# A fourth MoE's second layer: fp32 products with the activations stationary, in place of fp16 high and low halves

**Profiler page.** The page is one execution under the profiler, slowest core; times in us unless marked ns, Lnnn a source line. Parts: engine busy times, 40 slices in busy tenths (PEclk is TensorE's granted clock), DMA queues, the critical chain, the costliest instruction groups (busy, mean ns, idle before and its releaser), DMA issues.

```text
span 440.8 us, 8998 instructions
## 1 busy us (share of the span) xinstructions
PE 356.3 (81%) x3356; PEld 204.3 (46%) x3356; DVE 375.1 (85%) x1287; ACT 212.7 (48%) x396; POOL 118.7 (27%) x126
## 2 busy tenths in 40 slices
PE   7879988869987477999999988903699597089994
PEld 3347443435775333666666655601344231046663
DVE  3987788899997688799999997788866978788997
ACT  2483455224103224888887764400355343039993
POOL 4000020100000000888888770000000017404442
PEclk9998999989999688999999999965799885589998
DMA  8900000000000000000000000000000001000000
GB/s 325 405 8 1 0 3 0 4 1 1 0 0 1 1 0 1 1 3 4 1 1 3 2 2 1 2 0 0 1 1 0 2 3 26 20 1 1 14 15 24
DMA packets 2938, 9.73 MB, mean 22 GB/s; under 512 B 592, under 2 KB 1232, under 8 KB 2768
## 3 DMA queue, kind: packets, MB, share of 16 engines
q1 hardware_dynamic: 1376, 5.23, 3.1%
q10 hardware_dynamic: 1008, 3.42, 1.9%
q0 software_dynamic: 512, 0.53, 0.5%
HBM read 8.63 MB, written 0.52 MB: 21 GB/s over the span
## 4 chain that ended last, share of the span: by engine, by line
PE 30%; DVE 22%; issue 4%; ACT 2%; POOL 1%; DMA 1%; DVEq 0%; ACTq 0%
PE bank L1481 8%; PE bank L1482 7%; PE bank L1512 6%; DVE both L964 6%; PE bank L1418 2%; DVE hx L1348 2%; DVE rs L1326 2%; PE bank L1878 2%; PE bank L1876 2%; DVE rs L1346 2%; POOL kvx_mem L389 1%; PE bank L1538 1%; DVE bst L677 1%; DVE xn L700 1%; DVE xn L702 1%
## 5 line engine op out<-in xcount | busy, mean ns | idle before, releaser
L361 POOL TENSOR_TENSOR kvx_mem<-kvx_mem 128x512 f16<-128x512 f32 x64 | 74.2, 1163 | 100.1 <-ACT kvx_mem L496 100.1
L1418 PE MATMUL bank<-xs 128*128 128x512 f16 x185 | 52.1, 442 | 37.1 <-DVE bst L677 35.7
L1512 PE MATMUL bank<-w_high,kvx_mem 128*128 128x64 f16 x768 | 60.0, 193 | 4.5 <-POOL kvx_mem L361 1.8
L1512 PEld LDWEIGHTS bank<-w_high,kvx_mem 128*128 128x128 f16 x768 | 52.6, 98 | 16.6 <-POOL kvx_mem L371 3.4
L1512 PE MATMUL bank<-w_low,kvx_mem 128*128 128x64 f16 x768 | 59.8, 193 | 0.0
L1481 PE MATMUL bank<-xs,w_high 128*128 128x512 f16 x128 | 50.1, 391 | 3.3 <-DVE kvx_mem L1018 2.7
L1512 PEld LDWEIGHTS bank<-w_low,kvx_mem 128*128 128x128 f16 x768 | 49.2, 98 | 7.3
L1418 PEld LDWEIGHTS bank<-xs 128*128 128x128 f16 x185 | 19.9, 111 | 66.1 <-DVE bst L677 37.4
L1482 PE MATMUL bank<-xs,w_low 128*128 128x512 f16 x128 | 50.0, 391 | 0.0
L1018 DVE SCALAR_TENSOR_TENSOR kvx_mem<-kvx_mem,bank 128x512 f32<-128x512 f32 x64 | 43.6, 683 | 4.9 <-ACT kvx_mem L491 3.9
L491 ACT ACTIVATE kvx_mem<-bank 128x512 f32<-128x512 f32 x64 | 38.1, 596 | 19.0 <-PE bank L1482 18.9
(11 more groups left out here) (359 smaller groups left out, 746.8 us busy)
## 6 DMA issues: line engine op xcount, KB each, us to landing
kvx_mem<-in_m SPq DMA_DIRECT2D x1, 2560.0 KB, 13.7
pack_l<-in_l ACTq DMA_DIRECT2D x1, 898.5 KB, 18.7
kvx_mem<-in_m SPq DMA_DIRECT2D x1, 768.0 KB, 18.6
pack_c<-in_c ACTq DMA_DIRECT2D x1, 648.0 KB, 5.8
pack_l<-in_l SPq DMA_DIRECT2D x1, 586.5 KB, 15.5
pack_x<-in_x SPq DMA_DIRECT2D x1, 512.0 KB, 5.5
pack_half<-in_half ACTq DMA_DIRECT2D x1, 512.0 KB, 7.8
pack_c<-in_c ACTq DMA_DIRECT2D x1, 512.0 KB, 14.1
```

The source lines that it names most:

```text
L361: nc.gpsimd.tensor_tensor(gl[:, n % DEPTH, :], gw[:, n % DEPTH, :], gh[:, n % DEPTH, :], ALU.subtract).then_inc(S["unit_low_pool"], 1)
L1418: T.matmul(bank[unused][:, :], xs[:, 0:P], xs[:, 0:512], start=True, stop=True)
L1512: mm = T.matmul(out_bank[:, at + 64 * t:at + 64 * t + 64], part[:, n % DEPTH, P * t:P * t + P], w[f"w2_{m}"][:, 64 * un:64 * un + 64], sta ...
```

**Timings so far.**

| what | value |
|---|---|
| span of the profiled execution | 440.8 us |
| PE busy, whole span | 356.3 us (81%) |
| DVE busy, whole span | 375.1 us (85%) |
| ACT / GpSimd busy, whole span | 212.7 us (48%) / 118.7 us (27%) |
| from 415 to 420 us, in the fourth MoE: PE / DVE / ACT / GpSimd busy, of 5.00 us | 4.75 / 4.79 / 5.00 / 2.32 us |
| granted PE clock in that stretch | 1.00 |
| first bias product of the second layer | starts at 398.59 us |
| last add of the fourth MoE on DVE | ends at 438.60 us |
| from the adds of one unit to those of the next but one, steady state | 2.33 us |

**Task.**

```python
    def _L3_ffn_ref(x, gate_w, gate_b, W1, b1, W2, b2):   # D = 64, H = 128, E = 8
        logits = xf @ gate_w + gate_b
        probs = jax.nn.softmax(logits, axis=-1)
        top2_vals, top2_idx = jax.lax.top_k(probs, 2)
        cw = jnp.zeros((N, Ee), dtype=xf.dtype).at[jnp.arange(N)[:, None], top2_idx].add(top2_vals)

        def step(acc, params):
            w1, bb1, w2, bb2, we = params
            h = jax.nn.gelu(xf @ w1 + bb1, approximate=False)
            y = h @ w2 + bb2
            return (acc + we[:, None] * y, None)
        out, _ = jax.lax.scan(step, jnp.zeros_like(xf), (W1, b1, W2, b2, cw.T))
...
    t = t + _L3_ffn_ref(_ln_t(t), L3_ffn_gate_w, L3_ffn_gate_b, L3_ffn_W1, L3_ffn_b1, L3_ffn_W2, L3_ffn_b2)
```

**Patch.** The second layer of the fourth MoE multiplies the fp32 activations (stationary) by fp32 weights: four products a unit, no halves of activations or weights. The second GELU result, both subtractions and the splitting of `w2_3` go. GpSimd instead scales `w2_3` by 64 once, early in the kernel, as the bias in the same bank is scaled; `w2_3` moves from the staged pack `m3` to the pack `w2`, which stays in place.

```diff
-    "w2": [("w2_0", P, 256), ("w2_2", P, 256)],
+    "w2": [("w2_0", P, 256), ("w2_2", P, 256), ("w2_3", P, 512)],
...
-    "m3": [("w1_3", P, 1024), ("w2_3", P, 512)],
+    "m3": [("w1_3", P, 1024)],
...
-            def plain_lows():
-
-                pool.wait_ge(S["routed"], 1)
-                for k in range(chunks * units[3]):
-                    if low_on_pool(3, k):
-                        n = first_unit[3] + k
-                        pool.wait_ge(S["unit_high"], added_before(3) + k + 1)
-                        nc.gpsimd.tensor_tensor(gl[:, n % DEPTH, :], g[:, n % DEPTH, :], gh[:, n % DEPTH, :],
-                                                ALU.subtract).then_inc(S["unit_low_pool"], 1)
-
+            pool.wait_ge(loaded["w2"], 16)
+            nc.gpsimd.tensor_scalar(K["w2_3"], K["w2_3"], WSCALE, 1.0, ALU.mult, ALU.mult)\
+                .then_inc(S["plain_scaled"], 1)
...
-                        for dst, done in ((g, "act_out"), (gh, "unit_high")):
-                            nc.scalar.activation(dst[:, n % DEPTH, :], bank[k % 4][:, :], ACT.Gelu,
-                                                 bias=K["b1_3"][:, k % units[m]:k % units[m] + 1],
-                                                 scale=1 / WSCALE).then_inc(S[done], 1)
+                        nc.scalar.activation(g[:, n % DEPTH, :], bank[k % 4][:, :], ACT.Gelu,
+                                             bias=K["b1_3"][:, k % units[m]:k % units[m] + 1],
+                                             scale=1 / WSCALE).then_inc(S["act_out"], 1)
...
             def plain_units(m):
-                N, n0 = chunks * units[m], first_unit[m]
-                for k in range(N + PLAIN_LAG):
-                    if k < N and not low_on_pool(m, k):
-                        n = n0 + k
-                        dve.wait_ge(S["unit_high"], added_before(m) + k + 1)
-                        V.tensor_tensor(gl[:, n % DEPTH, :], g[:, n % DEPTH, :], gh[:, n % DEPTH, :],
-                                        ALU.subtract).then_inc(S["unit_low_vec"], 1)
-                    if k >= PLAIN_LAG:
-                        add_output(m, k - PLAIN_LAG)
-
+                for j in range(chunks * units[m]):
+                    add_output(m, j)
...
-            weight_lows(["rw0", "w1_0", "rw1", "rw2", "w1_2", "rw3", "w2_3"])
+            weight_lows(["rw0", "w1_0", "rw1", "rw2", "w1_2", "rw3"])
...
                     if k >= hb:
-                        if m == 3:
-                            pe.wait_ge(S["unit_high"], added_before(3) + k - hb + 1)
-                        else:
-                            pe.wait_ge(S["act_out"], n - hb + 1)
+                        pe.wait_ge(S["act_out"], n - hb + 1)
...
+                    if m == 3:
+                        pe.wait_ge(S["act_out"], n + 1)
+                        for t in range(4):
+                            mm = T.matmul(out_bank[:, 64 * t:64 * t + 64], g[:, n % DEPTH, P * t:P * t + P],
+                                          K["w2_3"][:, 64 * un:64 * un + 64], start=False, stop=True,
+                                          skip_group_check=True)
+                        mm.then_inc(S["second_out"], 1)
+                        return
                     pe.wait_ge(S["unit_high"], added_before(m) + k + 1)
```

More of the change, by code:

```diff
@@ L51 @@
          ("m1", "wu_1"), ("m1", "w2_1"), ("l2", "convw"), ("r", "rw2"), ("m2", "w1_2"), ("l2", "cbT"),
-         ("r", "rw3"), ("m3", "w1_3"), ("m3", "w2_3")]
+         ("r", "rw3"), ("m3", "w1_3")]
 SPLIT_COLS = 512
 PACK_OF = {name: pk for pk, name in SPLIT}
-HIGHS = ["w1_1", "wu_1", "w2_1", "w1_3", "rw0", "w1_0", "rw1", "rw2", "w1_2", "rw3", "w2_3",
+HIGHS = ["w1_1", "wu_1", "w2_1", "w1_3", "rw0", "w1_0", "rw1", "rw2", "w1_2", "rw3",
          "convw", "cbT"]
@@ L233, in metaformer @@
             "consts_set ones_set negid_set mask4_set center_set centred wc_in x_T x_chan wq_centred wq_in res_T res_chan qkv_out qkv_in sq_ready qk_normed q_T q_chan kv_out kv_sq "
-            "norm_begun kvn_out heads_ready gate_out gmax_ready gexp_ready gated wf_in wf_out "
+            "plain_scaled norm_begun kvn_out heads_ready gate_out gmax_ready gexp_ready gated wf_in wf_out "
             "logits_out sub_ready exp_ready comb_ready comb_T comb_act comb_vec b2_ready "
@@ L392, in _ @@
                     .then_inc(S[f"gathered{x // 4}"], 16)
-            plain_lows()
         @block.scalar
@@ L538, in _ @@
             low_pieces_in(5, 6)
-            for name in HIGHS[5:11]:
+            for name in HIGHS[5:10]:
                 weight_high(name)
@@ L547, in _ @@
             low_pieces_in(6, 8)
-            for name in HIGHS[11:]:
+            for name in HIGHS[10:]:
                 weight_high(name)
@@ L1552, in moe @@
                 chan_ready(f"ln{2 * m + 1}")
-                if m in DIRECT:
-                    split_weights(f"w2_{m}")
+                if m == 1:
+                    split_weights("w2_1")
                 else:
@@ L1577, in moe @@
                     pe.wait_ge(S["b2_both"], 1)
+                    pe.wait_ge(S["plain_scaled"], 1)
                     for k in range(N + PLAIN_LAG - 1):
```

**Effect.** Run time went up by 0.87%.

| | before | after |
|---|---|---|
| median of five runs | 441.60 us (440.43 to 442.79) | 446.23 us (443.99 to 447.29) |
| span of the profiled execution | 440.8 us | 444.4 us |
| first bias product of the fourth MoE's second layer | 398.59 us | 398.69 us |
| last add on DVE ends | 438.60 us | 442.25 us |
| from the one to the other | 40.01 us | 43.56 us |

The ratio is 1.0087, with a 95% interval of 1.0057 to 1.0117: the kernel became slower. The two traces reach the stage within 0.1 us of each other and leave it 3.65 us apart, so the stage holds all of the 3.6 us between the two spans.

A forecast was written before the change was run, and what follows sets the result against it. The PE bounds the fourth MoE: from 398.6 us, 32 to 35 us of second layer and bias, 12 of first layers and 1.1 at the end give 443.9 to 446.8 us for the adds; kernel 447.3 us, range 443.5 to 452.0.

The forecast's parts named there:

- The bound before: Fourth MoE, kernel before: DVE is the engine without slack, 2.33 us for two units; the PE uses about 1.0 of 1.17.
- The new bound: Fourth MoE after the change: the PE takes 1.44 to 1.53 us a unit; DVE, ACT and GpSimd wait for it.
- The load as the pace: Fourth MoE's fp32 products: with 64 moving columns the 128-column load, 106 ns, sets the pace, 0.11 to 0.12 us a record.
- The rival: Fourth MoE: fp32 loads hide, PE stays near 1.0 us, DVE's 0.96 us sets the pace, 433 us; faster had chance 0.14.
- The size: Whole fourth MoE stage: 5.3 to 8.2 us more, with the adds ending at 443.9 to 446.8 us instead of 438.6.
- the second layer of a unit: PE, fourth MoE: eight fp32 records a unit, 0.90 to 0.99 us, beside 0.107 for the bias and 0.43 first layer.
- The price of a record: PE, fourth MoE: each of the two recorded instructions of an fp32 product takes 0.11 to 0.12 us.
- The saving at the start: Early in the kernel: the weight splitting that goes saves perhaps half a microsecond.

**Why the prediction was right, and which term was too large.**

**The cause.** In the fourth MoE the change puts four fp32 products a unit, with 128 stationary columns and 64 moving ones, in place of sixteen fp16 ones. They are recorded as eight instructions, each with a load of 128 fp32 columns, and the loads start 0.111 us apart: 0.84 us a unit where the sixteen fp16 products had taken 0.46 us. The PE's unit rose to 1.38 us, past the 1.17 us that DVE had set, and the stage went from 40.01 to 43.56 us. The kernel takes 446.23 us instead of 441.60, a ratio of 1.0087 (1.0057 to 1.0117).

**The bound before: right.** The prediction named DVE as the engine that set the pace of the stage, with 2.33 us for two units. With the second GELU, the subtractions and the low-half products left out, DVE's adds moved to 0.96 us apart and the kernel took 434.06 us (0.9827, 0.9792 to 0.9861). That kernel relieved ACT and the PE too, so it doesn't single out DVE; the trace of the kernel before does, with DVE at 1.17 us a unit and ACT's two activations, back to back, at 1.14. The gain that the change was after existed, 8.7 us in the stage, but only as both reliefs came together and the PE had time for them.

**The new bound: right.** The prediction said that the PE would take over and DVE, ACT and GpSimd would wait. DVE waits 15.2 us for the fp32 products in the stage, ACT 19.4 us for the first layer's. When the second GELU and the subtractions were put back beside the fp32 products, the unit stayed at 1.38 us. With two of the four products left out the unit became 0.96 us, DVE's, and the stage 31.5 us.

**The load as the pace: right, and shown.** The prediction took it from load durations of earlier stages, 190 ns for 128 fp32 columns and 137 ns for 64, so 0.83 ns a column or 106 ns a load, and put a record at 0.11 to 0.12 us. Measured, from the second record of a unit on: 0.111 us. With 16 moving columns instead of 64 it was 0.111 us too; with 64 stationary ones instead of 128 it was 0.058 us, and 0.058 us as well with 64 stationary and 16 moving. That is 0.83 ns a column and about 0.005 us on top. The Trainium skill (TensorE: Matmul & The Clock Gate, LDWEIGHTS) gives a load as its columns divided by 1.2, in ns; as an estimate by that page, 107 ns for 128 columns and 53 ns for 64. The trace agrees in the slope and has 4 to 5 ns more at both widths, 111 and 58 ns a record. The Trainium skill has on the same page (TensorE: Matmul & The Clock Gate, Weight-path perf modes) a fast weight load for 128 columns of a type that isn't fp32. By that rule the fp16 products keep cheap loads that the fp32 ones lose; the trace agrees as far as it can show it, as fp16 products with the same 128 stationary columns stood 0.03 us apart.

**The rival: refuted.** It was that the fp32 loads would hide, so that the PE stays near 1.0 us and the kernel takes 433 us. With 256 moving columns, in an earlier stage of the kernel before, the fp32 records are 0.216 us apart and the load doesn't show; with 64, and with 16, it is what shows. The prediction read these records as 0.23 us apart, from a row that takes in a longer first gap; ten in a row behind it give (2.32 - 0.38) / 9 = 0.216:

```profile
120.48 2.32 PE L1764 MATMUL bank<-big,pack_c 128*128 128x256 f32 x10
```

**The size: one term too large.** The prediction added 5.3 to 8.2 us, and 6.1 in the likeliest case; the traces show 3.65 us and the medians 4.6. The term that was too large is the second layer of a unit, put at 0.90 to 0.99 us where 0.84 was measured; the unit took 1.38 us instead of 1.44 to 1.53, and over 32 units that is 2 to 5 us. The price of a record was right. Two other things were not. Eight times 0.11 to 0.12 us is 0.88 to 0.96, not 0.90 to 0.99. And all eight loads were counted beside the bias product, while the first of them starts with the bias product and runs behind it, so that the second record comes 0.06 us after the first and not 0.11: 0.06 and seven times 0.111 make 0.84. With two of the four products left out the unit fell by 0.45 us, four full records, and the 0.06 us stayed. With the measured unit the same sum closes: 28 units of 1.38 us and 4 of 0.95 us are 42.4 us, 1.1 us for the last adds make 43.5 us, and 43.56 us was measured.

**The saving at the start: not seen.** The prediction gave half a microsecond to the weight splitting that falls away early. The stage is reached at 398.69 us instead of 398.59; and kernels that don't differ ahead of it reached it at 397.6 to 401.3 us, so a saving of that size is lost in the spread.

**What to carry to other kernels.**

Count loads before passes: for fp32 products with few moving columns (64 and 16 here), the time went by the number of stationary columns loaded, and going from split fp16 to fp32 trades cheap loads for dear ones even where it cuts sixteen products to four. The load's price could be read from earlier stages of the same trace, as the difference between two widths: 106 ns by that reading, 111 measured. Look too for what the first load of a group can run behind. A change that relieves the bounding engine should be priced on the engine that takes its work: here a gain of nearly 9 us was there once DVE and ACT were both relieved, and the PE had only 0.17 us a unit to spare.

**What the runs showed of the hardware that was not expected.**

- Where products of 128*64 tiles stand between products of 128*128 tiles, about 0.10 to 0.14 us more pass at each border, and the first narrow load doesn't run behind the product ahead of it. This made the kernel with half as many stationary columns take 441.42 us, where 433 to 436 had been expected: some 0.24 us a unit, nearly 8 us in the stage.
- Between fp32 records that follow each other, the moving columns cost nothing here: 0.111 us with 128 stationary columns and 0.058 us with 64, each with 64 moving columns and with 16. They showed only at the ends of a group: 0.03 to 0.04 us a unit.
- The first fp32 load of a unit starts with the bias product ahead of it. Eight records so take 0.84 us and not 0.89. A mean over the group (0.84 / 8 = 0.105) hides both this and the true spacing.
- In two kernels the PE ran at half its clock while it made the first layer's early products of this stage (mean granted clock 0.76 and 0.78 from 395 to 402 us; the products stood 0.43 us apart instead of 0.21), where in the kernel after it had all of it. By an estimate from these shares (0.24 and 0.22 of 7 us) it delayed the stage by 1.5 to 1.7 us, and it hid part of what those kernels gained; only the timelines of the full-clock part could be compared. What made the clock come back later there was not tried.
